# Scales of the first tiles on GpSimd, all q transposes on TensorE, and a new order of steps in a gated cross-attention layer

**Trace summary.** How to read it: one execution, slowest core, us unless ns; L and a number is a source line. 1 busy time by engine, 2 the same in 40 slices (tenths; PEclk the granted TensorE clock), 3 DMA queues, 4 the chain that set the end, 5 groups by cost and what they waited for, 6 DMA issues and landing times.

```text
span 174.0 us, 2690 instructions
## 1 busy us (share of the span) xinstructions
PE 163.1 (94%) x980; PEld 142.5 (82%) x980; DVE 114.6 (66%) x253; ACT 63.4 (36%) x91; POOL 46.1 (27%) x72
## 2 busy tenths in 40 slices
PE   5939696999999999999999999999999999999992
PEld 5933253997799999868689789988979999999992
DVE  4877899999999959898877435066718720531331
ACT  3299887689322929504720043011001210200000
POOL 8135001501008850155949320000150420000000
PEclk9996999999999999999999999999999999999999
DMA  5999999565384397320310024001201020112003
GB/s 151 385 418 406 388 385 383 178 247 212 121 291 195 121 315 227 80 95 13 60 73 0 4 41 140 0 0 47 77 0 47 0 77 0 47 42 81 4 0 121
DMA packets 13837, 23.81 MB, mean 137 GB/s; under 512 B 5248, under 2 KB 9344, under 8 KB 13824
## 3 DMA queue, kind: packets, MB, share of 16 engines
q1 hardware_dynamic: 13680, 23.63, 38.6%
q10 hardware_dynamic: 144, 0.01, 0.1%
HBM read 18.39 MB, written 4.19 MB: 130 GB/s over the span
## 4 chain that ended last, share of the span: by engine, by line
PE 82%; DVE 8%; issue 4%; POOL 3%; DMA 2%; DVEq 0%; POOLq 0%
PE bank_s L1055 14%; PE bank_t L1055 13%; PE bank_f L1055 12%; PE bank_a L998 11%; PE bank_s L1062 7%; PE bank_t L1062 7%; PE bank_f L1062 6%; PE bank_x L1032 4%; PE bank_s L1085 3%; PE bank_t L1085 3%; DMA sc<-in_scalars 2%; PE bank_f L1085 2%; DVE stats L678 1%; DVE sums L806 1%; DVE xs L717 1%
## 5 line engine op out<-in xcount | busy, mean ns | idle before, releaser
L998 PE MATMUL bank_a<-ctxq,qT 128*128 128x512 f16 x112 | 28.5, 393 | 4.3 <-ACT qT L509 2.7
L553 ACT ACTIVATE xT_hi<-bank_x 128x512 fp32r<-128x512 f32 x16 | 9.5, 597 | 51.2 <-PE bank_x L1032 51.0
L998 PEld LDWEIGHTS bank_a<-ctxq,qT 128*128 128x128 f16 x112 | 10.0, 100 | 17.7 <-ACT qT L509 2.9
L460 POOL TENSOR_TENSOR xs<-xs,bias 128x1024 f32<-128x1024 f32 x8 | 21.0, 2631 | 7.7 <-DVE xn L745 7.5
L1055 PE MATMUL bank_t<-w_hi,xT_lo 128*128 128x400 f32 x64 | 22.6, 354 | 0.0
L1055 PE MATMUL bank_s<-w_hi,xT_lo 128*128 128x400 f32 x64 | 22.3, 349 | 0.1
L1055 PE MATMUL bank_t<-w_hi,xT_hi 128*128 128x400 f32 x64 | 22.1, 345 | 0.0
L1055 PE MATMUL bank_s<-w_hi,xT_hi 128*128 128x400 f32 x64 | 22.0, 344 | 0.0
L1055 PE MATMUL bank_f<-w_hi,xT_lo 128*128 128x360 f32 x64 | 20.9, 327 | 0.0
L1055 PE MATMUL bank_f<-w_hi,xT_hi 128*128 128x360 f32 x64 | 20.8, 326 | 0.0
L531 ACT ACTIVATE ctxq<-ring,sc,cc 128x1024 uint8<-128x1024 f32 x13 | 15.6, 1236 | 10.1 <-DMA ring<-in_ctx 8.8
(11 more groups left out here) (120 smaller groups left out, 293.3 us busy)
## 6 DMA issues: line engine op xcount, KB each, us to landing
ring<-in_ctx SPq DMA_DIRECT2D x13, 512.0 KB, 5.0
xs<-in_x SPq DMA_DIRECT2D x7, 512.0 KB, 5.9
out_y<-xs SPq DMA_DIRECT2D x8, 312.0 KB, 2.2
ring<-in_weights SPq DMA_DIRECT2D x4, 400.0 KB, 5.5
xs<-in_weights SPq DMA_DIRECT2D x4, 400.0 KB, 7.0
out_y<-xs SPq DMA_DIRECT2D x8, 200.0 KB, 1.9
xs<-in_ctx SPq DMA_DIRECT2D x3, 512.0 KB, 11.5
ring<-in_weights SPq DMA_DIRECT2D x3, 360.0 KB, 7.9
```

Of the source, the lines that this page charges most:

```text
L460: pool.tensor_tensor(xs[:, t, :], xs[:, t, :], bias[:, :], ALU.add).then_inc(biased, 1)
L553: act.activation(xT_hi[:, t % 2, n * 4:(n + 1) * 4, :], xbank[n][:, :].rearrange("p (k c) -> p k c", c=P), ACT.Copy).then_inc(xT_hi_done, 1)
L998: return pe.matmul(attn_bank(t, n)[:, :], qT[:, t % Q_SLOTS, k, :], ctxq[:, k, n * HALF:(n + 1) * HALF], start=(k == 0), stop=(k == KC - 1))
```

**Starting point.**

| | before |
|---|---|
| median time | 176.39 us |
| profiled execution: its own time / span | 175.83 / 174.0 us |
| TensorE matmuls busy | 163.1 us (94%) |
| VectorE busy | 114.6 us (66%) |
| ScalarE busy | 63.4 us (36%) |
| GpSimd busy | 46.1 us (27%) |
| TensorE on the chain that ended last | 82% of the span |

**Computes.**

```python
def fake_quant(x, s, z):
    return (clip(round(x / s + z), 0, 255) - z) * s

# x (2, 512, 1024), ctx (2, 1024, 1024), all float32
q1 = fake_quant(layernorm(x), x1_scale, x1_zp)
q2 = fake_quant(ctx, x2_scale, x2_zp)
x = x + tanh(g_xattn) * (q1 @ q2)

y = layernorm(x)
base = y @ W_base.T + b_base                    # 1024 x 1024
w = sparsemax(y @ W_router.T + b_router)        # 8 experts
h = einsum('bsd,edr->bser', y, lora_A)          # rank 16
out = x + tanh(g_ffn) * (base + einsum('bser,bse,ero->bso', h, w, lora_B))
```

**Modification.** The scale of tiles 0 and 1 was computed on VectorE with only the power on GpSimd; now GpSimd does all five steps, as for the other tiles. The same holds for the second variance of those tiles: epsilon is added on GpSimd instead of VectorE. The DMA transposes of q for tiles 4 to 7 are gone, and TensorE transposes all eight tiles. All five lists of steps are in a new order; the lists below show the early part.

```diff
@@ GpSimd
+zero_ctx(1) zero_ctx(7) zero_q(0) zero_ctx(6) zero_ctx(4) zero_q(1)
+q_scales(0) q_scales(1) q_scales(2) rsqrt2(0) q_scales(3) ...
-zero_ctx(1) zero_ctx(0) zero_ctx(6) zero_ctx(7) zero_q(0)
-q_power(0) q_power(1) zero_ctx(2) zero_q(1) q_scales(2) rsqrt2(0) ...
 def rsqrt2(t):
     pool.wait_ge(moments2, t + 1)
-    if t < 2:
-        pool.tensor_tensor(rs2[:, t % 2:t % 2 + 1], var_first[:, t, 1:2], minus_half[:, 0:1], ALU.pow)\
-            .then_inc(rs2_ready, 1)
-        return
+    if t >= 1:
+        pool.wait_ge(rs2_ready, t)
     then_wait(pool.tensor_tensor(var2[:, :], mv2[:, t % 2, 1:2], eps[:, :], ALU.add))
     ...
@@ ScalarE
 def q_out(t):
-    if t < TPB:
-        act.wait_ge(q_turned, t + 1)
-        turned = q_bank(t)
-    else:
-        act.wait_ge(q_flipped_in, 16 * (t - TPB + 1))
-        turned = q_flipped[:, :, :]
+    act.wait_ge(q_turned, t + 1)
     ...
-round_ctx(0,0) sum_rows(0) round_ctx(0,1) q_out(0) round_ctx(0,2..5) q_out(1)
-round_ctx(0,7) high_part(W1[0]) high_part(W1[1]) col_out(0,0) col_out(0,1) q_out(2)
-sum_rows(1) high_part(W2[1], W1[3], W2[2], W1[2]) xT_high(0,0) high_part(W2[0]) xT_high(0,1) ...
+round_ctx(0,1) sum_rows(0) q_out(0) round_ctx(0,0) q_out(1) round_ctx(0,2) round_ctx(0,4)
+round_ctx(0,3) round_ctx(0,5) round_ctx(0,7) high_part(W1[1]) high_part(W1[0]) q_out(2)
+col_out(0,0) col_out(0,1) sum_rows(1) scale_bias() high_part(W2[1]) xT_high(0,0)
+high_part(W1[3]) xT_high(0,1) high_part(W2[0], W1[2], W3[1], W3[0], W2[2], W2[3]) q_out(3) ...
@@ VectorE
-zero_ctx(4) zero_ctx(3) quantiser_constants() tile_moments(0) zero_ctx(5) q_scales(0) quantise(0)
-term_constants() tile_moments(1) q_scales(1) quantise(1) tile_moments(2)
-add_chunk(0,0,0..2) quantise(2) add_chunk(0,1,0) round_ctx(0,6) add_chunk(0,1,1..2)
-add_attention(0,0) low_part(W1[0]) add_attention(0,1) low_part(W1[1]) add_terms(0)
-norm_moments(0) add_attention(1,0) normalise(0) add_attention(1,1) tile_moments(3) xT_low(0,0) ...
+zero_ctx(3) zero_ctx(5) zero_ctx(0) zero_ctx(2) quantiser_constants() tile_moments(0)
+term_constants() tile_moments(1) quantise(0) quantise(1) tile_moments(2)
+add_chunk(0,0,0) add_chunk(0,0,1) quantise(2) add_chunk(0,0,2) round_ctx(0,6) add_chunk(0,1,0..2)
+add_attention(0,0) low_part(W1[1]) add_attention(0,1) low_part(W1[0]) add_terms(0)
+norm_moments(0) add_attention(1,0) add_attention(1,1) normalise(0) tile_moments(3) xT_low(0,0)
+add_terms(1) xT_low(0,1) low_part(W1[3], W2[1], W2[0]) quantise(3) ...
@@ TensorE
-turn_q(0) attend_chunk(0,0..2) turn_q(1) attend_chunk(0,3..7) attend_chunk(1,0) sum_batch(0)
-attend_chunk(1,1) turn_q(2) attend_chunk(1,2..7) attend_half(2,0) turn_x(0,0) attend_half(2,1)
-turn_x(0,1) layer_high(0,SECOND,0) layer_high(0,FIRST,0) layer_high(0,FIRST,1) ...
+turn_q(0) turn_q(1) attend_chunk(0,0..1) attend_chunk(1,0) attend_chunk(0,2) attend_chunk(1,1)
+turn_q(2) attend_chunk(0,3..7) attend_chunk(1,2) sum_batch(0) attend_chunk(1,3..7)
+attend_half(2,0) attend_half(2,1) turn_x(0,0) turn_x(0,1) layer_high(0,FIRST,0)
+layer_high(0,SECOND,0) layer_high(0,FIRST,1) layer_high(0,THIRD,0) first_tile_low(FIRST,0) ...
+turn_q(4), turn_q(5), turn_q(6), turn_q(7) between the layer steps of tiles 1 to 3
@@ SyncE, loads in the order of issue
-x0 ctx(0,0) x1 x2 ctx(0,1..7) W1[0] W1[1] W1[3] W2[0] x3 W2[1] W3[0] W1[2] W2[2] lora_b bias ...
+x0 x1 ctx(0,1) ctx(0,0) x2 ctx(0,2) ctx(0,4) ctx(0,3) ctx(0,5..7) W1[1] W1[0] W1[3] W3[0]
+W2[1] x3 lora_b bias W2[3] W2[0] W1[2] W2[2] W3[1] W3[2] W3[3] ...
-flip_q(4) flip_q(5) flip_q(6) flip_q(7)
```

More of the change, by code:

```diff
@@ L79, in flamingo_layer @@
     ROUNDED = {"V": [(0, 6)],
-               "S": [(0, 0), (0, 1), (0, 2), (0, 3), (0, 4), (0, 5), (0, 7), (1, 1), (1, 3), (1, 4), (1, 0),
-                    (1, 6), (1, 2), (1, 5), (1, 7)]}
-    LOWERED = {"V": [W1[0], W1[1], W1[3], W2[0], W2[1], W1[2], W2[2], W3[1], W2[3], W3[0], LB, W3[2], W3[3]],
+               "S": [(0, 1), (0, 0), (0, 2), (0, 4), (0, 3), (0, 5), (0, 7), (1, 2), (1, 1), (1, 3), (1, 0),
+                    (1, 4), (1, 5), (1, 7), (1, 6)]}
+    LOWERED = {"V": [W1[1], W1[0], W1[3], W2[1], W2[0], W1[2], W3[0], W2[2], W2[3], W3[1], LB, W3[2], W3[3]],
                "G": []}
-    RAISED = [W1[0], W1[1], W2[1], W1[3], W2[2], W1[2], W2[0], W2[3], W3[1], W3[3], W3[0], W3[2], LB]
-    ZEROED = {"V": [4, 3, 5], "G": [1, 0, 6, 7, 2]}
+    RAISED = [W1[1], W1[0], W2[1], W1[3], W2[0], W1[2], W3[1], W3[0], W2[2], W2[3], W3[3], W3[2], LB]
+    ZEROED = {"V": [3, 5, 0, 2], "G": [1, 7, 6, 4]}
     with ExitStack() as stack:
@@ L97, in flamingo_layer @@
         q_16 = sb("q_16", [P, 2, D], FP16)
-        q_flipped = sb("q_flipped", [P, KC, P], FP16)
         spent = sb("spent", [P, D], UINT8)
@@ L126, in flamingo_layer @@
         var_e = sb("var_e", [P, 1], FP32)
-        var_first = sb("var_first", [P, 2, 2], FP32)
-        rs_first = sb("rs_first", [P, 2], FP32)
-        sd_first = sb("sd_first", [P, 2], FP32)
         rs = sb("rs", [P, 1], FP32)
@@ L187, in flamingo_layer @@
         q_turned = sem("q_turned")
-        q_flipped_in = sem("q_flipped_in")
         qT_ready = sem("qT_ready")
@@ L198, in flamingo_layer @@
         q_scale = sem("q_scale")
-        first_power = sem("first_power")
-        first_scale = sem("first_scale")
         rows_ready = sem("rows_ready")
@@ L230, in ctx_is_zeroed @@
             eng.wait_ge(ctx_zeroed[by], ZEROED[by].index(k) + 1)
-        def scales_ready(eng, t):
-            if t < 2:
-                eng.wait_ge(first_scale, t + 1)
-            else:
-                eng.wait_ge(q_scale, t - 1)
         def low_ready(eng, item):
@@ L318, in _ @@
             early, late = slice(c1.start, c2.stop), c3
[L320 to L325, removed]
             def store(t, part):
@@ L335, in _ @@
             load_first_x(1)
+            load_x(1)
+            load_ctx(0, 1)
             load_ctx(0, 0)
-            load_x(1)
             load_x(2)
-            load_ctx(0, 1)
             load_ctx(0, 2)
+            load_ctx(0, 4)
             load_ctx(0, 3)
-            load_ctx(0, 4)
             load_ctx(0, 5)
@@ L345, in _ @@
             load_ctx(0, 7)
+            load_w(W1[1])
             load_w(W1[0])
-            load_w(W1[1])
             load_w(W1[3])
+            load_w(W3[0])
+            load_w(W2[1])
+            load_x(3)
+            load_lora_b()
+            load_bias()
+            load_w(W2[3])
             load_w(W2[0])
-            load_x(3)
-            load_w(W2[1])
-            load_w(W3[0])
             load_w(W1[2])
             load_w(W2[2])
-            load_lora_b()
-            load_bias()
             load_w(W3[1])
-            load_w(W2[3])
+            load_w(W3[2])
             load_w(W3[3])
+            load_x(4)
+            load_ctx(1, 2)
+            load_ctx(1, 3)
+            load_x(5)
             load_ctx(1, 0)
             load_ctx(1, 1)
[L362 to L366, removed]
+            store(0, 0)
             load_ctx(1, 6)
-            load_ctx(1, 3)
-            store(0, 0)
             load_ctx(1, 5)
             load_x(6)
+            load_ctx(1, 4)
+            load_ctx(1, 7)
+            store(0, 1)
             load_x(7)
[L373 to L376, removed]
             store(1, 0)
             store(1, 1)
-            flip_q(6)
             store(2, 0)
-            flip_q(7)
             store(2, 1)
@@ L421, in q_scales @@
                 pool.wait_ge(moments, t + 1)
-                if t == 2:
+                if t == 0:
                     pool.wait_ge(steps_ready, 1)
@@ L425, in q_scales @@
                 then_wait(pool.tensor_tensor(rs[:, :], var_e[:, :], minus_half[:, 0:1], ALU.pow))
-                pool.wait_ge(q_rounded, t - 1)
+                if t >= 2:
+                    pool.wait_ge(q_rounded, t - 1)
                 pool.tensor_scalar(qa[:, i], rs[:, :], INV1, 1.0, ALU.mult, ALU.mult)
@@ L462, in _ @@
             zero_ctx(1)
-            zero_ctx(0)
-            zero_ctx(6)
             zero_ctx(7)
             zero_q(0)
-            q_power(0)
-            q_power(1)
-            zero_ctx(2)
+            zero_ctx(6)
+            zero_ctx(4)
             zero_q(1)
+            q_scales(0)
+            q_scales(1)
             q_scales(2)
@@ L479, in _ @@
             add_bias(1)
+            add_bias(2)
+            q_scales(6)
             rsqrt2(3)
-            q_scales(6)
+            add_bias(3)
             q_scales(7)
-            add_bias(2)
-            add_bias(3)
             rsqrt2(4)
+            rsqrt2(5)
             add_bias(4)
-            rsqrt2(5)
             add_bias(5)
@@ L500, in q_out @@
             def q_out(t):
-                if t < TPB:
-                    act.wait_ge(q_turned, t + 1)
-                    turned = q_bank(t)
-                else:
-                    act.wait_ge(q_flipped_in, 16 * (t - TPB + 1))
-                    turned = q_flipped[:, :, :]
+                act.wait_ge(q_turned, t + 1)
                 if t >= Q_SLOTS:
```

(307 more changed lines are left out.)

**Estimate beforehand.** The prediction took TensorE to bound the kernel from its first layer tile on: 176.4 + 1.8 for four q transposes - 0.7 for an earlier layer start = 177.5 us, range 175.4 to 179.4.

**Effect.** The kernel now needs 2.5% more time.

| | before | after |
|---|---|---|
| median time | 176.33 us | 181.15 us |
| ratio of after to before | | 1.025 (95% interval 1.017 to 1.033) |
| profiled execution: its own time / span | 175.83 / 174.0 us | 181.63 / 179.8 us |
| TensorE matmuls busy | 163.1 us | 167.3 us |
| first layer matmul starts | 31.60 us | 33.35 us |

The account below looks back on a forecast made before the run.

Parts of the forecast that it names:

- a possible gain: Ahead of the layer: regrouped ScalarE work, with fewer weight transfers before the last context chunk, brings it 3 us forward; 175.2 us.
- The added work: On TensorE from the layer's start: four q transposes (tiles 4 to 7) leave the DMA queue, 4 x 0.46 = 1.8 us more.
- The expected gain ahead of the layer: Tile 2's second attention half, 1.73 us, moves into TensorE's 1.5 us wait; the layer starts 0.5 to 1.0 us earlier.
- One reading of the trace before: Ahead of the layer: VectorE's sums wait for the last context chunk, rounded at 18.90 to 20.14; reordered loads help little.
- The GpSimd scales: Ahead of the context: the whole GpSimd chain takes about 2.7 us, longer than the mixed one, but has slack.

**Why the prediction was wrong.**

**The main cause of the slowdown is the wait for the bias.** The prediction was 177.5 us with the layer starting 0.5 to 1.0 us earlier; the kernel took 181.15 us (176.33 before) and the layer started 1.75 us later, at 33.35 instead of 31.60. The new order puts the scaling of the bias ahead of the high part of the first x tile on ScalarE. The bias is issued at 23.21, behind the load of lora_b, which waits for a landing slot, and needs 6.88 us to land, with nine other loads under way for a part of that time. ScalarE was idle for 4.66 us until 30.18; VectorE's low part and TensorE's first layer matmul came behind it, and TensorE waited 3.2 us. With nothing changed but the bias load issued at 15.8 instead of 23.2, the time fell to 178.67 us: about 2.5 of the 4.8 us lost, with ratios to the kernel before of 1.010 (1.005 to 1.016) against 1.025 (1.017 to 1.033). Most of the rest is the work of the four added transposes, 2.05 us when they were tried alone.

**The step that failed.** The prediction followed VectorE from normalise through the moments of tile 3 to the low part of x, and never ScalarE's high part of x, which the low part is computed from. It put the new order on ScalarE at no cost and took it as a possible gain, without asking when the data of the step that had moved up would land; the runs showed a ScalarE wait of 4.66 us there. The diff showed both halves: the scaling had moved ahead of the high part of x, and the load of the bias still stood behind eighteen others, lora_b's the last of them. In the kernel before, the bias had been issued at 24.69, needed 6.2 us, and was scaled at 34.69 without a wait. The Trainium skill, page PSUM — Partial Sum Buffer, section Engine vs sequencer instructions, states that the queues of ScalarE, VectorE and GpSimd are strict FIFO. The trace agrees: the turn of x ran from 29.09 and its high part, which needs no bias, ran at 31.99, after the bias and one weight.

**A cost that the prediction left out: the clock.** Between the turn of x and 33.35 TensorE stood idle, and the granted clock went from 1.00 to 0.50, the lower of its two levels; it was back near 38. The first 16 layer matmuls took 5.1 us, against 2.9 us before the change and 1.59 + 1.46 = 3.05 us with the bias loaded early. With 36 extra matmuls in the wait, the clock stayed at 1.00 and one matmul took 0.33 us instead of 0.50, which shows the idle stretch as the reason. The share of the time is not shown: that kernel's median was 180.52 us, 0.6 us less, within the spread of the runs. The Trainium skill, page TensorE: Matmul & The Clock Gate, section What's actually happening, says that the gate is set by how busy the engine has been recently; this trace agrees, with 0.50 after the idle stretch and 1.00 again near 38, in the matmuls that had started at 33.35.

**The added work was sized rightly.** The prediction put 1.8 us on four more q transposes, on an engine without a hole. The kernel before with these transposes alone took 178.27 us against 176.22 us: 2.05 us, all four in the chain that ended last at 0.45 to 0.46 us each.

**The expected gain ahead of the layer isn't there, even without the wait.** The attention of tile 2 did move into TensorE's wait, which shrank from 1.5 to 1.0 us. But the first layer matmul hangs on VectorE. With the bias loaded early it started at 31.48 instead of 31.60, a gain of 0.1 us where 0.5 to 1.0 had been forecast. VectorE's low part of x started at the same time in the kernel before (the first row) and with the bias loaded early (the second):

```profile
30.73 0.64 DVE L755 TENSOR_TENSOR xT_lo<-bank_x,xT_hi 128x512 fp32r<-128x512 f32 x1
30.73 0.69 DVE L696 TENSOR_TENSOR xT_lo<-bank_x,xT_hi 128x512 fp32r<-128x512 f32 x1
```

In the kernel before it was done at 31.37, 0.23 us ahead of the layer's start, so a shorter wait of TensorE could gain no more than that unless VectorE's own chain became shorter. It did not: the attention add of 0.66 us only moved from behind normalise to ahead of it, and the last context chunk was rounded from 19.61 instead of 18.90. One reading of the trace before was off as well: the prediction let VectorE's sums wait for that chunk, but it was rounded by 20.14, and the last sum began at 20.64, right behind the sum before it. So even without the wait for the bias the forecast of 177.5 us was 1.2 us short of the 178.67 us measured, and the missing gain makes up 0.6 us of that.

**The GpSimd scales** did no harm that the trace shows. The chain for tile 0 took from 5.62 to 7.46 us. Tile 1's codes waited 1.73 us for theirs, yet VectorE rounded them at 11.37 instead of 12.18, and the chain that ended last has no piece of GpSimd after the change (3% of the span before). They weren't tried alone. But with the bias loaded early the changed kernel took 178.67 us, and the kernel before with only the four transposes moved took 178.27 us, so the scales and the rest of the new order together cost about 0.4 us at that point, which is within the intervals.

**What stays open.** How the 2.5 us that the bias cost divide between the late start and the half clock is not shown. The changed kernel's trace has 1.75 us of the one and about 2.2 us of the other, but it is of the longest of its four runs, and the run with the filled wait, which has the late start at the full clock, was shorter by no more than the spread. Moving the scaling behind the weights, instead of loading the bias earlier, gave 179.19 us: the start came to 31.31, but the weights behind the bias in the queue then held TensorE for 0.3 + 0.8 us.

**What to carry to other kernels.**

When a step moves up in an engine's list, look up when each of its operands lands, not only what the step costs: a step of 1.15 us that nothing early needs held three engines, because its load stood late in a crowded queue. Follow the chain to the bounding engine through every engine that touches the tile. And look past the cure: with the step moved back, the next late loads of the same queue came to light, and with the load moved ahead they did not hold TensorE (179.19 and 178.67 us, with intervals that overlap).

**What the runs showed of the hardware.**

A wait of 3.2 us ahead of the first layer matmul cost TensorE its full clock, which in this profile was still at the lower level 4 us after the matmuls had started again; with the bias loaded early two waits of 1.0 us, with a turn of 1.09 us between them, left it at 1.00. The bias, a load of 512 KB, took 6.88 us to land when issued at 23.2 and 8.0 us when issued at 15.8, with the DMA engines busy all through both stretches (DMA share 1.00 and 0.99).
